# A DLRM tower on one core: the first tile's second layer ahead of the third gram, paired field products, and a new order of the last stage

**Profiler page.** The page is one execution under the profiler, slowest core; times in us unless marked ns, Lnnn a source line. Parts: engine busy times, 40 slices in busy tenths (PEclk is TensorE's granted clock), DMA queues, the critical chain, the costliest instruction groups (busy, mean ns, idle before and its releaser), DMA issues.

```text
span 146.3 us, 4929 instructions
## 1 busy us (share of the span) xinstructions
PE 108.2 (74%) x2190; PEld 102.2 (70%) x2190; DVE 100.1 (68%) x194; ACT 39.2 (27%) x93; POOL 95.6 (65%) x103
## 2 busy tenths in 40 slices
PE   0000596577968984696999099999999879999982
PEld 0000595576857973696898099999889669999971
DVE  6399979999999989958637132070433499999510
ACT  0897000000093900000531303340741024103221
POOL 2777777778777877777777777777777778600000
PEclk9999999855797589559999857999999955999999
DMA  4959999910000045000002621014003301300000
GB/s 98 354 193 339 372 430 333 364 18 11 7 11 11 11 102 101 10 11 7 11 11 57 119 45 11 6 24 103 13 11 65 68 13 31 62 2 0 4 0 1
DMA packets 8577, 12.59 MB, mean 86 GB/s; under 512 B 2576, under 2 KB 6498, under 8 KB 8428
## 3 DMA queue, kind: packets, MB, share of 16 engines
q1 hardware_dynamic: 3943, 8.81, 18.2%
q10 hardware_dynamic: 1540, 2.67, 6.5%
q0 software_dynamic: 3072, 0.79, 4.9%
HBM read 9.73 MB, written 0.03 MB: 67 GB/s over the span
## 4 chain that ended last, share of the span: by engine, by line
PE 34%; POOL 23%; DVE 21%; issue 11%; ACT 6%; ACTq 2%; DMA 2%; DVEq 0%
POOL emb_b L288 23%; PE ps_look L676 8%; PE ps_look L621 7%; DVE onehot L462 6%; DVE pairs L473 6%; PE ps_h L621 4%; PE ps_h L676 4%; PE ps_gram L656 3%; DVE tbl L445 3%; PE ps_gram L645 3%; ACT gram L339 3%; PE ps_h L713 3%; DVE tbl L450 2%; ACTq L319 2%; PE ps_gram L621 2%
## 5 line engine op out<-in xcount | busy, mean ns | idle before, releaser
L288 POOL DMA_INDIRECT emb_b<-in_tbl,ids x96 | 95.0, 990 | 31.1 <-issue 28.6
L621 PE MATMUL ps_look<-tbl,onehot 128*128 128x96 bf16 x236 | 19.0, 248 | 22.0 <-DVE onehot L462 21.3
L339 ACT ACTIVATE gram<-ps_gram 50x400 f32<-50x400 f32 (+1 forms) x40 | 18.7, 467 | 55.3 <-PE ps_gram L645 54.5
L676 PE MATMUL ps_h<-z,w 126*128 126x128 f32 (+2 forms) x264 | 32.3, 282 | 0.0
L621 PEld LDWEIGHTS ps_look<-tbl,onehot 128*128 128x128 bf16 x236 | 16.0, 123 | 23.0 <-DVE tbl L450 16.3
L676 PEld LDWEIGHTS ps_h<-z,w 126*128 126x128 f32 (+2 forms) x264 | 31.3, 198 | 0.2
L526 DVE COPY gram<-ps_gram 38x304 f32<-38x304 f32 (+1 forms) x24 | 12.1, 504 | 21.2 <-PE ps_gram L645 20.6
L462 DVE TENSOR_SCALAR onehot<-id_all,iota_f 128x1280 bf16<-128x1280 f16 (+2 forms) x56 | 24.9, 504 | 0.6 <-PE ps_look L621 0.4
L645 PE MATMUL ps_gram<-emb_t 16*50 16x50 f32 (+1 forms) x1024 | 15.6, 227 | 7.4 <-issue 5.3
L645 PEld LDWEIGHTS ps_gram<-emb_t 16*50 16x50 f32 (+1 forms) x1024 | 13.3, 125 | 9.8 <-issue 6.3
L621 PE MATMUL ps_h<-tbl,onehot 128*128 128x96 bf16 x154 | 13.3, 259 | 3.1 <-DVE pairs L473 2.6
(11 more groups left out here) (43 smaller groups left out, 78.5 us busy)
## 6 DMA issues: line engine op xcount, KB each, us to landing
id_all<-id_scratch SPq DMA_DIRECT2D x4, 832.0 KB, 11.8
w<-in_w_slots SPq DMA_DIRECT2D x1, 2816.0 KB
emb_b<-in_tbl,ids POOLq DMA_INDIRECT x96, 2.5
tbl<-in_small_tbl ACTq DMA_DIRECT2D x2, 400.0 KB, 4.0
tbl<-in_small_tbl ACTq DMA_DIRECT2D x3, 256.0 KB, 5.2
z<-gram SPq DMA_DIRECT2D x8, 80.0 KB
w<-in_W_top SPq DMA_DIRECT2D x1, 512.0 KB, 14.2
z<-gram SPq DMA_DIRECT2D x3, 144.0 KB
```

The costliest lines, as they stand in the source:

```text
L288: pool.indirect_dma_start(out=emb_b[:, t % 2, k, 0:DIM], out_offset=None, in_=a[f"tbl_{BIG[k]}"], in_offset=bass.IndirectOffsetOnAxis(ap=i ...
L339: act.activation(samples(t, r, q, half), filled(t, q, half), ACT.Copy).then_inc(gram_out_act, 1)
L621: last = pe.matmul(look_bank(t, b)[:, 2 * PARTS * k:2 * PARTS * (k + 1)], lhsT=onehot[:, c % OH_RING, s - GROUPS[g][0], :], rhs=tbl3[:, at ...
L676: return pe.matmul(h1_at(t, c), lhsT=w1[0:r, s, c * P:(c + 1) * P], rhs=z[0:r, t % 2, s, :], start=start, stop=stop)
```

**Timings so far.**

- median of 3 runs: 149.53 us (149.51 to 151.32)
- profiled execution, its own time: 148.16 us
- its span in the profile: 146.3 us
- mean granted TensorE clock: 0.872
- PE busy: 108.2 us (74%)
- VectorE (DVE) busy: 100.1 us (68%)
- ScalarE (ACT) busy: 39.2 us (27%)
- GpSimd (POOL) busy: 95.6 us (65%)
- gathers, 96 of them: 95.0 us busy, 28.6 us of issue between them
- multiplications of the last tile's late fields, L532: 12, mean 591 ns
- their sums, L542: 12, mean 878 ns
- chain that ended last, by engine: PE 34%, POOL 23%, DVE 21%, issue 11%

**Computes.**

```python
e = jnp.stack([tbl_0[ids[:, 0]], ..., tbl_49[ids[:, 49]]], axis=1)      # (512, 50, 16)
gram = jnp.einsum('bid,bjd->bij', e, e)
z = gram[:, _I_IDX, _J_IDX]                                             # the 1225 pairs i < j
h = jnp.concatenate([z, dense_ctx], axis=1)                             # (512, 1241)
h = jnp.maximum(h @ W_top1 + b_top1, 0.0)                               # (1241, 512)
h = jnp.maximum(h @ W_top2 + b_top2, 0.0)                               # (512, 256)
y = h @ W_top3                                                          # (256, 1)
```

**Modification.** Four things. `second(0)` goes ahead of `gram_round(2, 0)`, and `third(0)` right behind that round. `early_slots(2, 0)` goes between `second(1)` and `gram_round(LAST, 1)`, and the early slots of the last tile's column blocks 0 and 1 go ahead of `gram_late`. The small and large fields of the last tile lie side by side in one tile `emb`, so that one multiplication covers all earlier fields, and from the third late field on, two fields are multiplied and summed at once (`last_dots_pair`). The order of late slots, flips and the second layer of tile 2 in the last stage is new; `third(2)` writes to a bank of `ps_gram`. The rows of the slots are laid out anew (49 rows for either late field of a slot).

```diff
-        emb_s = sb("emb_s", [P, TILES, NS, PAD], f32)
-        emb_b = sb("emb_b", [P, 2, NB, PAD], f32)
+        emb = sb("emb", [P, 2 * NS + 2 * FIELDS, PAD], f32)
-        prod = sb("prod", [P, 2, FIELDS - 1, DIM], f32)
+        prod = sb("prod", [P, 2, 2, FIELDS - 1, DIM], f32)
...
+        def y_at(t):
+            return ps_gram[QUADS - 1][:, 0:1] if t == LAST - 1 else ps_h2[:, 2 * P:2 * P + 1]
...                                                     # ScalarE
-            last_to_z(0)
-            last_to_z(1)
-            last_to_z(2)
+            for s in range(5):
+                last_to_z(s)
             relu1(2)
-            last_to_z(3)
+            last_to_z(5)
             relu2(2)
-            last_to_z(4)
+            relu1(LAST)
             copy_y(2)
-            last_to_z(5)
-            relu1(LAST)
             relu2(LAST)
             copy_y(LAST)
...                                                     # VectorE
+            def last_dots_pair(k):
+                f = EARLY + k + 1
+                dve.wait_ge(last_in[k], 16)
+                dve.wait_ge(last_in[k + 1], 16)
+                dve.tensor_tensor(prod[:, k // 2 % 2, :, 0:f, :],
+                                  emb[:, LAST_AT:LAST_AT + f, 0:DIM].rearrange("p (o f) d -> p o f d", o=1
+                                                                               ).broadcast_to((P, 2, f, DIM)),
+                                  emb[:, LAST_AT + f - 1:LAST_AT + f + 1, 0:DIM].rearrange("p (k o) d -> p k o d", o=1
+                                                                                           ).broadcast_to((P, 2, f, DIM)),
+                                  ALU.mult).then_inc(prod_ok, 1)
+                dve.wait_ge(prod_ok, SINGLE + (k - SINGLE) // 2 + 1)
+                dve.tensor_reduce(dots[:, k // 2, :].rearrange("p (k f) -> p k f", k=2)[:, :, 0:f],
+                                  prod[:, k // 2 % 2, :, 0:f, :], axis=AX.X, op=ALU.add).then_inc(dots_ok, 2)
...
-            for k in range(LATE):
+            for k in range(SINGLE):                     # SINGLE = 2
                 last_dots(k)
+            for k in range(SINGLE, LATE, 2):
+                last_dots_pair(k)
...                                                     # TensorE
+            second(0)
             gram_round(2, 0)
-            second(0)
+            third(0)
             first(1, 0)
-            third(0)
             gram_round(2, 1)
             first(1, 1)
             first(1, 2)
             first(1, 3)
             gram_round(LAST, 0)
             second(1)
+            early_slots(2, 0)
             gram_round(LAST, 1)
             third(1)
-            for c in range(HIDDEN1 // P):
-                early_slots(2, c)
-
-            gram_late()
+            early_slots(2, 1)
+            early_slots(2, 2)
+            early_slots(2, 3)
             early_slots(LAST, 0)
             early_slots(LAST, 1)
+            gram_late()
             early_slots(LAST, 2)
+            early_slots(LAST, 3)
             flip(0)
-            early_slots(LAST, 3)
             flip(1)
-            late_slots(LAST, LATE_SLOT, LATE_SLOT + 1)
+            late_slots(LAST, LATE_SLOT, LATE_SLOT + 2)
             pe.wait_ge(late_z_in[2], 32)
-            late_slots(2, LATE_SLOT, LATE_SLOT + 3)
+            late_slots(2, LATE_SLOT, LATE_SLOT + 2)
             flip(2)
-            late_slots(2, LATE_SLOT + 3, SLOTS)
-            late_slots(LAST, LATE_SLOT + 1, LATE_SLOT + 3)
+            late_slots(2, LATE_SLOT + 2, LATE_SLOT + 4)
             flip(3)
-            second(2)
-            late_slots(LAST, LATE_SLOT + 3, LATE_SLOT + 4)
+            late_slots(LAST, LATE_SLOT + 2, LATE_SLOT + 3)
+            late_slots(2, LATE_SLOT + 4, SLOTS - 1)
             flip(4)
+            late_slots(2, SLOTS - 1, SLOTS)
+            late_slots(LAST, LATE_SLOT + 3, LATE_SLOT + 5)
+            second_half(2, 0)                           # one column block of second(2)
+            flip(5)
+            second_half(2, 1)
+            late_slots(LAST, LATE_SLOT + 5, SLOTS)
             third(2)
-            late_slots(LAST, LATE_SLOT + 4, LATE_SLOT + 5)
-            flip(5)
-            late_slots(LAST, LATE_SLOT + 5, SLOTS)
-            second(LAST)
+            last_second()                               # as second(LAST) was
             third(LAST)
```

More of the change, by code:

```diff
@@ L64 @@
 LATE_SLOT = 5
[L65 to L68, removed]
+LATE_AT = FIELDS - 1
+LATE_ROWS = 2 * LATE_AT
+MOVES = [(98, 18, 5, 6, 0, 12), (0, 32, 0, 5, 0, 33), (37, 32, 0, 5, 0, 28), (69, 27, 0, 5, 0, 23),
+         (96, 22, 0, 5, 0, 18), (116, 11, 5, 6, 0, 6), (32, 5, 0, 5, 32, 33), (118, 5, 0, 5, 0, 1)]
 DENSE_AT, DENSE_ROWS, DENSE_SLOTS = 123, 4, 4
-SLOT_ROWS = [127] * 4 + [123] + [126] * 6
+SLOT_ROWS = [127] * 4 + [123] + [127] * 6
 SP_MOVES = [3, 4, 4, 4]
+SMALL_AT = [0, NS, 2 * NS, 2 * NS + FIELDS]
+BIG_AT = [SMALL_AT[2 + t % 2] + NS for t in range(TILES)]
+LAST_AT = SMALL_AT[TILES - 1]
 OH_RING = 6
+SINGLE = 2
 def dlrm_tower(nc, a, out):
@@ L257, in late_move @@
             def late_move(t, k):
-                rows = LATE_AT + k
-                sp.dma_start(z[LATE_AT * k:LATE_AT * k + rows, t % 2, LATE_SLOT:SLOTS, :],
-                             gram[0:rows, EARLY + k:FIELDS:2, :]).then_inc(late_z_in[t], 16)
+                sp.dma_start(z[LATE_AT * k:LATE_AT * (k + 1), t % 2, LATE_SLOT:SLOTS, :],
+                             gram[0:LATE_AT, EARLY + k:FIELDS:2, :]).then_inc(late_z_in[t], 16)
             for t in range(2):
@@ L288, in gather @@
                 pool.indirect_dma_start(
-                    out=emb_b[:, t % 2, k, 0:DIM], out_offset=None, in_=a[f"tbl_{BIG[k]}"],
+                    out=emb[:, BIG_AT[t] + k, 0:DIM], out_offset=None, in_=a[f"tbl_{BIG[k]}"],
                     in_offset=bass.IndirectOffsetOnAxis(ap=ids[:, t, NS + k:NS + k + 1], axis=0),
@@ L361, in late_move @@
                 act.dma_start(z[LATE_AT:LATE_ROWS, t % 2, LATE_SLOT:SLOTS, :],
-                              gram[0:FIELDS - 1, EARLY + 1:FIELDS:2, :]).then_inc(late_z_in[t], 16)
+                              gram[0:LATE_AT, EARLY + 1:FIELDS:2, :]).then_inc(late_z_in[t], 16)
             def last_to_z(s):
@@ L388, in copy_y @@
                 act.wait_ge(layer3, t + 1)
-                act.activation(y[:, t:t + 1], ps_h2[:, 2 * P:2 * P + 1], ACT.Copy).then_inc(y_ok, 1)
+                act.activation(y[:, t:t + 1], y_at(t), ACT.Copy).then_inc(y_ok, 1)
             high_part(0)
@@ L431, in _ @@
             dve.memset(warm[:, 0:1], 0.0).then_inc(warm_ok, 1)
-            dve.memset(emb_b[:, :, :, DIM:], 0.0).then_inc(pad_ok, 1)
-            dve.memset(emb_s[:, :, :, DIM:], 0.0).then_inc(pad_ok, 1)
+            dve.memset(emb[:, :, DIM:], 0.0).then_inc(pad_ok, 1)
             dve.wait_ge(ids_t_in, 16)
@@ L478, in pick_rows @@
                 dve.wait_ge(pairs_ok, len(BANKS) * (t + 1))
-                dve.tensor_copy(emb_s[:, t, :, 0:DIM], pairs[:, :, 0, :]).then_inc(even_ok, 1)
+                dve.tensor_copy(emb[:, SMALL_AT[t]:SMALL_AT[t] + NS, 0:DIM], pairs[:, :, 0, :]).then_inc(even_ok, 1)
                 if t == 0:
@@ L482, in pick_rows @@
                 dve.wait_ge(even_ok, t + 1)
-                dve.copy_predicated(emb_s[:, t, :, 0:DIM],
+                dve.copy_predicated(emb[:, SMALL_AT[t]:SMALL_AT[t] + NS, 0:DIM],
                                     odd[:, t, :].rearrange("p (f o) -> p f o", o=1).broadcast_to((P, NS, DIM)),
@@ L498, in turn_small @@
                 if t == 0:
-                    dve.wait_ge(pad_ok, 2)
+                    dve.wait_ge(pad_ok, 1)
                 if t >= 2:
@@ L502, in turn_small @@
                 dve.wait_ge(small_ok, t + 1)
-                dve.transpose(emb_t[:, t % 2, :, 0:NS].rearrange("p s f -> p f s"), emb_s[:, t, :, :]
+                dve.transpose(emb_t[:, t % 2, :, 0:NS].rearrange("p s f -> p f s"), emb[:, SMALL_AT[t]:SMALL_AT[t] + NS, :]
                               ).then_inc(turned_small, 1)
@@ L509, in turn_early @@
                     dve.transpose(emb_t[:, t % 2, :, NS + k0:NS + k1].rearrange("p s f -> p f s"),
-                                  emb_b[:, t % 2, k0:k1, :]).then_inc(turned, 1)
+                                  emb[:, BIG_AT[t] + k0:BIG_AT[t] + k1, :]).then_inc(turned, 1)
             def turn_late(t):
@@ L528, in last_dots @@
             def last_dots(k):
-                big = EARLY - NS + k
-                b = LAST % 2
+                f = EARLY + k
                 dve.wait_ge(last_in[k], 16)
-                dve.tensor_tensor(prod[:, k % 2, 0:NS, :], emb_s[:, LAST, :, 0:DIM],
-                                  emb_b[:, b, big:big + 1, 0:DIM].broadcast_to((P, NS, DIM)), ALU.mult
+                dve.tensor_tensor(prod[:, k // 2 % 2, k % 2, 0:f, :], emb[:, LAST_AT:LAST_AT + f, 0:DIM],
+                                  emb[:, LAST_AT + f:LAST_AT + f + 1, 0:DIM].broadcast_to((P, f, DIM)), ALU.mult
```

(33 more changed lines are left out.)

**Predicted.** Bound by POOL's serial gathers up to 127 us, then TensorE nearly without idle time. The lead offsets the wait for moves; clock and end gains take 1.0 to 1.2 us off 149.53: 148.4 us, 146.2 to 150.0 in 8 of 10 cases.

**Outcome.** New time over old: 1.0256, so slower.

| | before | after |
|---|---|---|
| median | 149.52 us, 4 runs (148.02 to 151.32) | 153.31 us, 4 runs (152.21 to 153.87) |
| ratio, 95% interval | | 1.0256 [1.0206, 1.0307] |
| profiled execution, its own time | 148.16 us | 153.87 us |
| its span | 146.3 us | 152.1 us |
| mean granted clock | 0.872 | 0.888 |

The kernel became 2.6% slower, with less busy time on TensorE and VectorE and a slightly higher mean clock. The time must therefore be a wait. The two profiled executions lie 5.7 us apart, wider than the medians (3.8 us), since the one of before is among the fastest of its kernel and the one of after the slowest of its four. Medians are of all executions and ratios of the fast ones alone, so that a ratio can differ from the quotient of two medians.

What follows compares the result with a forecast made beforehand.

Steps and rivals of the forecast that it cites:

- The size of the wait: At the last tile's early slots, ahead of the late gram: TensorE arrives near 110.5 us and waits about 3 us.
- The step that failed: After that wait: the two early-slot blocks take 2.2 us and end near 116, with the old order's same work done.
- a lead of 2.8 us: At the last tile's first gram round: about 2.8 us of the earlier start survive; extra early slots leave 1.8 us.
- its sentence on the other side: New 3 us wait drops the clock; work up to first flips loses some 3 us: 151 us; over 2% slower 0.05.
- 0.5 us as a gain: In the 30 matmuls at the lower clock (5.69 us): 20 at most run differently, for perhaps 0.5 us.
- The lead of 3 us: Second layer moved into the third gram's 4.1 us wait costs nothing; tile 1's first layer starts about 3 us sooner.
- pairing saves some 3 us of VectorE work: In the late fields: one fixed cost fewer per single field and four per pair, some 3 us of VectorE work.
- off the path: VectorE's saving from pairing does not shorten the kernel as long as TensorE holds the end.
- Of the end: In the last stage: tile 2's second layer covers the 0.37 us wait and one more like it.

Runs made afterwards that it cites:

- the kernel without the wait for moves: Changed kernel, order kept, but the two early-slot blocks ahead of the late gram multiply tile 2's slots, the moves' wait standing behind it: 147.58 us, ratio 0.9892.

**Why the prediction was wrong.**

**The outcome and its cause.** The kernel went from 149.52 to 153.31 us, 2.6% slower (ratio 1.0256, interval 1.0206 to 1.0307), where 148.4 us was forecast. The main cause is one order: two blocks of the last tile's early slots stand ahead of the late gram and, with it, ahead of work that was ready, while the moves that bring their data to `z` are under way. With the late gram alone put back in front of them, and all else of the change kept, the kernel took 148.96 us (0.9985). The same order alone, made in the kernel before, took 154.50 us (1.0459). With the order kept but the blocks fed from data that was already there, their own products left out, it took 147.58 us (0.9892).

**The size of the wait was right.** The prediction said that TensorE would wait about 3 us for the moves. It waited 3.8 us. From the end of the last tile's gram round to the data in `z` it took 7.8 us (7.7 in the kernel with this order alone), with 4.0 us of work to put in between.

**The step that failed** is the one after it: that the two blocks would take 2.2 us and end near 116 us, "where the old order would have had the same work done", so that the wait would come to nothing. They ended at 122.4 us. Three terms of it were mis-sized. TensorE came to the wait at 114.5 us, not 110.5. It waited 3.8 us, not 3.2. And the blocks took 4.1 us, not 2.2, most of it at half the clock. As an amount of work the comparison was fair: at 116 us the kernel before was 2.1 us into its late gram. But it let a lead of 2.8 us, gained further ahead, pay for the wait. In the profiled execution the lead was not there, and the wait stayed. The kernel before, at the same place:

```profile
108.64 4.71 PE L676 MATMUL ps_h<-z,w 127*128 127x128 f32 x40
113.87 4.55 PE L656 MATMUL ps_gram<-emb_t 16*50 16x12 f32 x248 [0.52 <-DVE emb_t L515]
119.28 0.36 PE L656 MATMUL ps_gram<-emb_t 16*50 16x12 f32 x8 [0.86 <-issue]
```

The old order has no wait for the moves: the late gram, 5.7 us of TensorE time that needs only gathered rows, covered their landing. In a queue that runs in order, to put work with late data ahead of work with ready data loses the wait outright.

**The clock.** The prediction put the fall of the clock into its sentence on the other side, with 151 us, and only 0.5 us as a gain into the sum. The granted clock went from 1.00 to 0.50, from 2.4 to 1.2 GHz, within a microsecond after the 3.8 us in which TensorE was idle. With the same stretch filled with matmuls of no use it stayed at 1.00 while the blocks ran, they took 2.5 us instead of 4.1, and the kernel took 150.62 us (1.0174) despite the added work. In the traces the fall of the clock cost 1.6 us; in the kernel's time it cost 1.2 us by the ratios and 2.7 us by the medians, and the intervals of the two ratios just overlap. The Trainium skill, "TensorE: Matmul & The Clock Gate", Part 1, says that the throttled state is the default and that activity releases it; the traces agree, in that the clock fell behind the idle stretch and held when the stretch was filled.

The sum over the two traces, in which TensorE's last matmuls end 5.5 us apart (144.13 and 149.58): TensorE's arrival 1.1 us later (113.35 to 114.49), plus 3.8 us of wait less 0.5 us that the old order waited for late rows; 2.3 us more for the four blocks of early slots and two flips (9.1 against 6.9 us), which now run at the lower clock almost throughout; less 0.7 us in the late gram and 0.6 us in the rest. That is the 5.5 us, to the rounding.

**The lead of 3 us did not hold.** The prediction moved tile 0's second layer into a wait of 4.1 us for gathered rows at no cost, so that all behind it would come about 3 us sooner. The layer could not start when the wait began: its input comes from a relu on ScalarE, which first issues tile 1's moves, 3.1 us of them, so that the relu began at 83.4 us and TensorE waited 2.5 us for it. The layer ran at the lower clock all the same (3.65 us against 3.72). The third gram started at 88.3 instead of 84.3 us, and tile 1's first layer at 90.5 instead of 89.9. Of this, 2.1 us are the chance of that execution, which was late before the first changed instruction. In three other profiled kernels with the same order here, tile 1's first layer started at 87.6 to 88.2 us, so that 1.7 to 2.3 us of the 3 were there. Little of it lasted. TensorE reached the last tile's slots or the late gram at 111.9, 113.0 and 115.2 us in them, against 113.4 before, since the clock fell in other places (in one of them the next 22 matmuls took 5.0 us instead of 2.6). By the medians the lead was worth nothing that can be measured: with this order undone in the changed kernel it took 153.32 us against 153.31, and with it undone beside the late gram 149.34 against 148.96. So this miss did not make the kernel slower than before, but it is the largest part of the distance to the forecast, 4.0 of the 6.5 us between 116 and 122.4 us.

**The pairs and the last stage.** That pairing saves some 3 us of VectorE work was right: the last tile's products and sums took 19.7 us instead of 22.9. That it is off the path as long as TensorE holds the end was right too: the kernel with pairs and the new last stage, and the two orders undone, took 149.34 us (1.002). Of the end the prediction expected about 0.5 us. In the traces the stretch from the second flip to the last matmul took 17.1 us instead of 17.7, but the medians cannot tell such a gain from nothing.

**What to carry to other kernels.**

Before work is pulled forward in an in-order engine, compare two times in the trace: from the event that starts its data's journey to the landing, and the engine's own ready work after that event. Here that was 7.8 us against 4.0 us, and moving the engine ahead as a whole does not shorten the wait, since the journey starts from the same engine. Keep ready work, even slow work like the late gram, in front of such a wait, and count the clock into the price of every wait of some microseconds.

**What the runs showed of the hardware that was not expected.**

A gather of GpSimd, 0.94 us as a rule, took longer where it began during one of VectorE's long multiplications of two tensors. GpSimd and VectorE in the changed kernel:

```profile
118.84 1.51 DVE L553 TENSOR_TENSOR prod<-emb 128x1312 f32<-128x1312 f32 x1
119.49 1.69 POOL L299 DMA_INDIRECT emb<-in_tbl,ids  x1 [0.30 <-issue]
...
121.90 1.58 DVE L553 TENSOR_TENSOR prod<-emb 128x1376 f32<-128x1376 f32 x1
122.73 1.56 POOL L299 DMA_INDIRECT emb<-in_tbl,ids  x1 [0.30 <-issue]
...
125.09 1.65 DVE L553 TENSOR_TENSOR prod<-emb 128x1440 f32<-128x1440 f32 x1
125.85 1.70 POOL L299 DMA_INDIRECT emb<-in_tbl,ids  x1 [0.30 <-issue]
```

Each of the three long gathers began during a multiplication and ended 0.8 us after it (121.18 and 120.35, 124.29 and 123.48, 127.55 and 126.74), as if it had stood still until then. Not every overlap does this: one that began at 115.73 us, together with a multiplication of 0.84 us, took 0.95 us. In the kernel without the wait for moves, four gathers took 2.17 to 2.38 us in this way. If the multiplications are the cause, the longer, paired ones slow the stream of gathers that feeds them. From 35 us on, no gather stands in the chain of work that ended last in the changed kernel; in the kernel without the wait for moves, one flip waited 0.19 us for the sums. The Trainium skill, "GPSIMD Engine Reference", section 1, says that GpSimd shares its SBUF interfaces with VectorE and contends with its instructions that have two SBUF inputs; these rows agree. No run isolated it, so the cause is not shown.

TensorE also paused in the late gram, at nearly the same place in all kernels, for 0.9 to 2.4 us, with nothing in the profile that it waited for. This was not settled.
